# Cross attention with folded value and output weights, four heads a slot, in a two-layer transformer kernel on Trainium2

## The chip, the cores and the metric

The kernel runs on one core of one Trainium2 chip. The metric is the time of one execution in device microseconds (us). Everything is float32. The engines are TensorE (PE, matrix products and transposes), VectorE (DVE), ScalarE (ACT), GpSimdE (POOL) and SyncE (SP), which issues most transfers.

## The reference, cut to what matters

Two transformer layers work on x of 4 samples, 512 positions, 128 features, with a context of 154 positions and 96 features. Each has a self attention, a cross attention to the context and an MLP, each behind a layer norm and added to x. Layer 0 has 16 heads of 8 features, layer 1 has 16 heads of 64. The change concerns layer 1, whose attention is

```
def _attn(xq, xc, Wq, Wk, Wv, Wo, bo):
    q = (xq @ Wq).reshape(B, N, HEADS, D_HEAD)
    k = (xc @ Wk).reshape(B, S, HEADS, D_HEAD)
    v = (xc @ Wv).reshape(B, S, HEADS, D_HEAD)
    scores = jnp.einsum('bnhd,bshd->bhns', q, k) * scale
    attn = jax.nn.softmax(scores, axis=-1)
    out = jnp.einsum('bhns,bshd->bnhd', attn, v).reshape(B, N, HEADS * D_HEAD)
    return out @ Wo + bo
x = _attn(_ln(x, g1, b1), _ln(x, g1, b1), Wq1, Wk1, Wv1, Wo1, bo1) + x
x = _attn(_ln(x, g2, b2), context, Wq2, Wk2, Wv2, Wo2, bo2) + x
x = _geglu_ff(_ln(x, g3, b3), Wp, bp, Wf, bf) + x
```

## The kernel before

Every engine's program is written out by hand from one timetable of numbered steps g, which `timetable()` works out when the kernel is built. In each step an engine does its share in a fixed order and waits on semaphores for what it needs of the others. PE's order in a step is: the scores of slot g, the transposes of slot g-3, the jobs of half-step 2g, one values product, the jobs of half-step 2g+1.

Layer 1's attentions are *runs*, one for each attention and sample, in the order of the list `RUNS`: (2, q) is the self attention of sample q, (3, q) its cross attention. A run is cut into *slots*, one a step. In a self run a slot is one pair of heads (64 + 64 rows of q and k) and one tile of 128 queries, so a pair has four slots. In a cross run a slot is one pair and two tiles, so a pair has two slots. In a slot PE makes the scores (L876) into two of four banks `ps_a`, DVE takes the row maxima (L1239), ACT the exponentials (L998 in self runs, L1001 in cross runs), DVE sums and normalises (L1250 to L1258), PE transposes the probabilities (L891 in self runs, L900 in cross runs) into `ps_b`, and ACT copies them to `p_t` (L1018, L1023). The values (L917) follow behind a pair's last slot, one key tile a step: both heads of the pair at once, each 64 output rows of the one bank `ps_o`. A cross run has two key tiles, of 128 and of 26 keys. DVE copies each pair's output to the ring `o_t` (L1291).

*Jobs* are everything else that goes through the one bank `ps_g`: q, k and v of the next pair (L707, L715), the four output products `y` of a run with Wo (L779, one for each query tile, eight matmuls over the pairs), the layer norm's transposes `ln` (L686), the MLP's `gate` and `lin` (L796) and `out` (L721). A job waits until the one before it was taken from the bank, by ACT for q, v and `ln`, by DVE for the others. Only the MLP of sample 3, the last, has the four banks of `ps_a` besides.

A sample's cross run can start only when its self run's `y` was added to x and normalised (`ready` in `second_layer`). Where that is later than the run before ends, the timetable delays the run's start; the steps between are called held slots. Where a cross run follows a self run, two steps are left without scores in any case. With the order of before seven slots are held ahead of (3, 2) and nineteen ahead of (3, 3).

In the shapes of the profile a float32 product stands as two recorded passes.

## Time and profile before

| | us |
|---|---|
| median of three runs | 1309.98 |
| lowest and highest | 1309.29, 1314.49 |
| the profiled execution | 1306.38 |
| its span on the core | 1304.6 |
| PE busy | 1199.0 |
| DVE busy | 862.3 |
| ACT busy | 825.1 |

The busy times are of the profiled execution. Layer 0 takes the first 423 us of the span and isn't touched by the change; the first scores of layer 1 start there. In a timeline each line is a group of like instructions, with the start in us, the time to the end of the group, engine, line, operation, tiles and shape; in brackets stands the idle time of the engine before it and what ended it. Ends of matmuls overlap the starts of the next ones, so what a group costs PE is the distance from its start to the next group's.

### The profile page before, as it was taken

How to read it: one execution, taken by the hardware profiler on the slowest of the kernel's cores; microseconds unless marked ns; L12 is line 12 of the kernel's file. 1: busy time of each engine (PE TensorE's matmuls, PEld its weight loads, DVE VectorE, ACT ScalarE, POOL GpSimd, SP SyncE). 2: the span in 40 equal slices, each digit the busy share in tenths (PEclk: the TensorE clock that was granted, in tenths of full speed). 3: DMA queues.
4: the chain of work that ended last, by engine and by line, in shares of the span. 5: the costliest groups of instructions: out<-in, count | busy, mean ns of one | idle time of the engine just before them, and what ended most of it. 6: DMA issues, size and time to landing. Idle time of an engine off the chain costs nothing.

```text
span 1304.6 us, 21412 instructions
## 1 busy us (share of the span) xinstructions
PE 1199.0 (92%) x7792; PEld 605.4 (46%) x7792; DVE 862.3 (66%) x1796; ACT 825.1 (63%) x1802; POOL 105.9 (8%) x169
## 2 busy tenths in 40 slices
PE   4799999999788899999999999899989999997996
PEld 2344444444434444445445645345645355354544
DVE  4788888756453577766676777566667766662673
ACT  3377777777565666775776576667546756761661
POOL 6110110211021010000000000000000000000000
PEclk9899999999898999999999999999999999999799
DMA  3312131132100000000000000000000000000000
GB/s 99 93 30 65 42 100 32 50 81 74 46 3 2 1 1 1 1 1 1 1 1 1 2 1 1 1 9 1 1 1 2 1 10 1 1 9 1 1 1 9
DMA packets 17488, 25.32 MB, mean 19 GB/s; under 512 B 5353, under 2 KB 9449, under 8 KB 16873
## 3 DMA queue, kind: packets, MB, share of 16 engines
q1 hardware_dynamic: 15912, 22.13, 6.5%
q0 software_dynamic: 1472, 1.82, 0.5%
q8 instruction: 64, 1.05, 0.3%
q14 instruction: 40, 0.32, 0.1%
HBM read 7.85 MB, written 1.05 MB: 7 GB/s over the span
## 4 chain that ended last, share of the span: by engine, by line
PE 77%; ACT 9%; DVE 9%; issue 3%; POOL 1%; DMA 1%; SPq 0%; ACTq 0%; DVEq 0%; POOLq 0%
PE ps_o L917 13%; PE ps_a L876 13%; PE ps_g L707 9%; PE ps_b L891 7%; PE ps_o L854 5%; PE ps_g L779 5%; PE ps_g L715 4%; PE ps_g L796 4%; PE ps_b L817 3%; PE ps_b L900 3%; PE ps_g L721 3%; ACT p_t L975 3%; PE ps_a L834 3%; DVE neg L1228 2%; PE ps_a L817 1%
## 5 line engine op out<-in xcount | busy, mean ns | idle before, releaser
L975 ACT ACTIVATE p_t<-ps_a 128x512 f32<-128x512 f32 (+1 forms) x384 | 207.7, 594 | 105.2 <-PE ps_a L834 101.9
L1239 DVE TENSOR_REDUCE neg_max<-ps_a 128x2 f32<-128x1024 f32 (+1 forms) x192 | 206.8, 1077 | 34.3 <-PE ps_a L876 33.1
L1018 ACT ACTIVATE p_t<-ps_b 128x512 f32<-128x512 f32 x256 | 139.0, 597 | 141.1 <-PE ps_b L891 139.9
L917 PE MATMUL ps_o<-p_t,v 128*64 128x512 f32 x768 | 206.3, 617 | 2.7 <-DVE o_t L1291 2.7
L876 PE MATMUL ps_a<-k,q 64*128 64x512 f32 (+1 forms) x1024 | 199.3, 488 | 1.2 <-ACT p L998 0.7
L998 ACT ACTIVATE p<-ps_a,neg_max 128x512 f32<-128x512 f32 x256 | 173.7, 689 | 7.8 <-DVE neg_max L1239 7.8
L891 PEld LDWEIGHTS ps_b<-ident_r,p_r 128*128 128x128 f32 x1024 | 94.9, 141 | 97.3 <-issue 72.3
L854 PE MATMUL ps_o<-p_t,v 128*32 128x256 f32 x1536 | 124.2, 396 | 7.3 <-issue 6.6
L707 PE MATMUL ps_g<-h_t,w 128*128 128x512 f32 x216 | 125.5, 664 | 4.8 <-DVE q_parts L1182 2.4
L876 PEld LDWEIGHTS ps_a<-k,q 64*128 64x128 f32 x1024 | 77.1, 191 | 105.0 <-issue 76.8
L1228 DVE TENSOR_REDUCE neg<-ps_b 128x1 f32<-128x512 f32 x171 | 112.3, 684 | 14.2 <-PE ps_b L817 13.4
L1250 DVE TENSOR_SCALAR p<-p,r_sum 128x512 f32<-128x512 f32 x256 | 118.2, 504 | 4.6
L891 PE MATMUL ps_b<-ident_r,p_r 128*128 128x128 f32 x1024 | 113.0, 255 | 0.3 <-ACT p_t L1018 0.3
L1023 ACT ACTIVATE p_t<-ps_b 128x512 f32<-128x512 f32 (+1 forms) x128 | 68.0, 585 | 64.5 <-PE ps_b L900 63.8
L817 PE MATMUL ps_b<-k,q 64*128 64x512 f32 (+1 forms) x341 | 102.1, 421 | 4.9 <-DVE neg L1228 2.9
L658 POOL TENSOR_TENSOR rstd<-var_eps,minus_half 128x4 f32<-128x4 f32 x24 | 24.6, 1027 | 883.6 <-DVE var_eps L1202 883.5
L834 PE MATMUL ps_a<-q,k 64*128 64x512 f32 x384 | 89.8, 426 | 0.1
L1291 DVE COPY o_t<-ps_o 128x512 f32<-128x512 f32 x64 | 44.2, 690 | 65.7 <-PE ps_o L917 65.6
L1001 ACT ACTIVATE p<-ps_a,neg_max 128x154 f32<-128x154 f32 x256 | 77.5, 383 | 5.7 <-DVE neg_max L1239 5.2
L817 PEld LDWEIGHTS ps_b<-k,q 64*128 64x128 f32 x341 | 47.1, 192 | 60.7 <-issue 40.8
L917 PEld LDWEIGHTS ps_o<-p_t,v 128*64 128x64 f32 x768 | 38.7, 135 | 75.4 <-issue 60.4
L779 PEld LDWEIGHTS ps_g<-w,o_t 128*128 128x128 f32 x512 | 59.6, 191 | 28.0 <-ACT v L1048 11.2
(101 smaller groups left out, 1521.0 us busy)
## 6 DMA issues: line engine op xcount, KB each, us to landing
q<-q_parts SPq DMA_DIRECT2D x128, 64.0 KB, 2.1
k<-k_parts SPq DMA_DIRECT2D x64, 64.0 KB, 2.0
w<-wimg_dram SPq DMA_DIRECT2D x2, 1088.0 KB, 5.6
w<-wimg_dram SPq DMA_DIRECT2D x2, 1024.0 KB, 5.4
k<-k_parts SPq DMA_DIRECT2D x64, 19.2 KB, 1.8
xs<-x_dram POOLq DMA_DIRECT2D x4, 256.0 KB, 4.4
out_dram<-xs SPq DMA_DIRECT2D x4, 256.0 KB, 2.2
w<-wimg_dram SPq DMA_DIRECT2D x1, 836.0 KB, 4.9
```

The source lines that it names most:

```text
L707: return pe.matmul(ps_g[:, 0:nk], W(f"w{kind}{a}", 128 * s, 128 * s + 128, rows), src[:, 0:nk], start=True, stop=True)
L817: last = pe.matmul(bank_max(n)[:, nk * v:nk * v + nk], q0[r % 2][64 * e:64 * e + 64, 2 * g4 + pp, 128 * t:128 * t + 128], k0[r % 2][64 * e ...
L834: pe.matmul(ps_a[:, n % 3, :], k0[r % 2][64 * e:64 * e + 64, 2 * g4 + pp, 128 * kt:128 * kt + 128], q0[r % 2][64 * e:64 * e + 64, 2 * g4 + ...
L854: last = pe.matmul(ps_o[32 * j:32 * j + 32, cols], v0[:, r % 2, kt, 4 * g4 + j, :], p_t[:, n % NPT, j, cols], start=kt == 0 and half == 0, ...
L876: last = pe.matmul(ps_a[:, 2 * (n % 2) + e, nk * t:nk * t + nk], q1[64 * e:64 * e + 64, par, cols], k1[64 * e:64 * e + 64, par, 0:nk], sta ...
L891: last = pe.transpose(ps_b[:, e, 128 * kt:128 * kt + 128].bitcast(F32R), p_r[:, n % NP, e, 128 * kt:128 * kt + 128], ident_r[:])
L917: last = pe.matmul(ps_o[row:row + 64, :], v1[:, at % NV, kt, row:row + 64], p_t[:, 2 * (at % 2) + e, kt, :], start=kt == 0, stop=kt == til ...
L975: act.activation(p_t[0:kn, m % NPT, 2 * pp + e, :], ps_a[0:kn, n % 3, :], ACT.Exp).then_inc(exp0_done[e], 1)
L998: last = act.activation(part, bank, ACT.Exp, bias=minus_max, scale=1.0, accum_out=row_sum[:, n % NR, e, t:t + 1])
L1018: act.activation(p_t[:, 2 * (at % 2) + half, :, cols], ps_b[:, half, :].rearrange("k (n q) -> k n q", n=4), ACT.Copy).then_inc(pt_copied, 1)
L1228: dve.tensor_reduce(neg0[:, m % 2, u, e, pp:pp + 1], bank_max(n), AX.X, ALU.max, negate=True).then_inc(max0_done[e], 1)
L1239: dve.tensor_reduce(neg_max[:, n % NR, :, 0:tu], ps_a[:, banks, 0:tu * nk].rearrange("q e (t k) -> q e t k", t=tu), AX.X, ALU.max, negate= ...
```

## The change

Per head, attn @ v @ Wo is the same as attn @ (context @ (Wv Wo)). The kernel after makes Wv Wo of layer 1's cross attention on the chip once (four `fold` jobs in the first self run, kept where layer 0's weights were), and v is then context @ (Wv Wo) with 128 columns a head. The outputs of all 16 heads are summed in the bank `ps_o` by accumulation. One copy `y_t`, four transposes and one addition replace eight copies and the four output products of a cross run.

A slot of a cross run is now four heads (two pairs) and one query tile, and a *unit* of four heads has four slots: as many slots in all as before. Each head's 26 last keys are written to 32 columns of their own, the four heads' together are one more transpose, and one more values product takes them for all four heads; their v comes from one job `x` a run. Normalising writes them there by a second multiplication. The run order puts self 3 before cross 1, and no run is delayed.

```diff
-    ("wq3", INNER), ("wk3", INNER), ("wv3", INNER), ("wo3", INNER), ("bo3", 128),
+    ("wq3", INNER), ("wk3", INNER), ("wv3", 8 * C), ("wo3", INNER), ("bo3", 128),
...
-RUNS = [(a, q) for a in range(2) for q in range(NQ)] + [(2, 0), (2, 1), (3, 0), (2, 2), (3, 1), (3, 2), (2, 3), (3, 3)]
+RUNS = [(a, q) for a in range(2) for q in range(NQ)] + [(2, 0), (2, 1), (3, 0), (2, 2), (2, 3), (3, 1), (3, 2), (3, 3)]
...
+def pairs_of(r):
+    return 1 if is_own(r) else 2
+def units(r):
+    return PAIRS // pairs_of(r)
+def unit_index(r, u):
+    return sum(units(x) for x in range(FIRST_1, r)) + u
...
+def outputs_before(r, u):
+    return sum(units(x) if is_own(x) else 1 for x in range(FIRST_1, r)) + (u if is_own(r) else 0)
+def own_outputs(r, u):
+    return sum(units(x) for x in range(FIRST_1, r) if is_own(x)) + u
...
+            def first_jobs(u):
+                return [("q", r, u, pp) for pp in range(pairs_of(r))] + [("k", r, u)]
...
+            if not is_own(r):
+                jobs[2 * (start[r] + 7) + 1] = ("x", r)
+            for u in range(units(r)):
+                x = 2 * (start[r] + QT * u)
+                for job in (first_jobs(u + 1) if u + 1 < units(r) else []) + [("v", r, u)]:
+                    jobs[x] = job
+                    x += 2
...
+        at = start[FIRST_1] + 28
+        for half in range(2):
+            for e in range(2):
+                at = place(at, ("fold", e, half))
...
+            at = start[r] + QT * (units(r) + 1) + LAG_C + 1
+            for t in range(QT if is_own(r) else 1):
                 at = place(at, ("y", r, t))
...
-        NV, NO = 3, 14
-        NP, NR = 5, 8
+        NV, NO = 3, 12
+        NP, NR = 4, 8
...
+        KP, TAILS = 160, 384
+        w_fold = w[0:C, AT["wq0"][0]:AT["wq0"][0] + 16 * 128]
```

The products and the transposes on PE (`fold_product`, `tail_product` and the folded branch of `v_product` are called from `product` for the jobs `fold`, `x` and `v`):

```diff
+                if r >= FIRST_1 and kind == "k" and not is_own(r):
+                    for pp in range(2):
+                        col = 128 * (2 * u + pp)
+                        last = pe.matmul(ps_g[:, KP * pp:KP * pp + nk], W("wk3", col, col + 128, rows), src[:, 0:nk],
+                                         start=True, stop=True)
+                    return last
...
+                if layer == 1 and not own:
+                    return pe.matmul(ps_g[:], src[:, 0:128], w_fold[:, 512 * u:512 * u + 512], start=True, stop=True)
...
+            def tail_product(r):
+                src = source(r, "v")[1]
+                for u in range(4):
+                    for j in range(4):
+                        last = pe.matmul(ps_g[32 * j:32 * j + 32, 128 * u:128 * u + 128], src[:, 128:KP],
+                                         w_fold[:, 512 * u + 128 * j:512 * u + 128 * j + 128], start=True, stop=True)
+                return last
+            def fold_product(e, half):
+                for i in range(4):
+                    pair = 4 * half + i
+                    last = pe.matmul(ps_g[0:C, 128 * i:128 * i + 128],
+                                     W("wv3", C * pair, C * pair + C)[64 * e:64 * e + 64],
+                                     W("wo3", 128 * pair, 128 * pair + 128)[64 * e:64 * e + 64], start=True, stop=True)
                 return last
...
                 elif kind == "y" and job[1] >= FIRST_1:
-                    r, t = job[1:]
-                    pe.wait_ge(o_copied, pair_index(r, PAIRS - 1) + 1)
-                    for s in range(PAIRS):
-                        last = pe.matmul(ps_g[:, 0:128], o_t[:, pair_index(r, s) % NO, 128 * t:128 * t + 128],
-                                         W(f"wo{RUNS[r][0]}", 128 * s, 128 * s + 128), start=s == 0, stop=s == PAIRS - 1)
+                    pe.wait_ge(o_copied, outputs_before(job[1], 0) + 1)
+                    for t in range(QT):
+                        last = pe.transpose(ps_g[:, 128 * t:128 * t + 128].bitcast(F32R),
+                                            y_t_r[:, 128 * t:128 * t + 128], ident_r[:])
...
                     for e in range(2):
-                        for kt, (k_, kn) in enumerate(KT[False]):
-                            for t in range(2):
-                                last = pe.transpose(ps_b[0:kn, e, 256 * kt + 128 * t:256 * kt + 128 * t + 128].bitcast(F32R),
-                                                    p_r[:, n % NP, e, SK * t + k_:SK * t + k_ + kn], ident_r[:])
-                        last.then_inc(pt_filled, 1)
-            def values(r, s, kt):
-                at = pair_index(r, s)
-                tiles = len(KT[is_own(r)])
+                        for pp in range(2):
+                            j = 2 * e + pp
+                            last = pe.transpose(ps_b[:, 0, 128 * j:128 * j + 128].bitcast(F32R),
+                                                p_r[:, n % NP, e, KP * pp:KP * pp + 128], ident_r[:])
+                    last.then_inc(pt_filled, 1)
+                    pe.transpose(ps_b[:, 1, 0:128].bitcast(F32R), p_r[:, n % NP, 0, TAILS:TAILS + 128],
+                                 ident_r[:]).then_inc(pt_filled, 1)
...
+                    if outputs_before(r, u) > 0 and (is_own(r) or u == 0):
+                        pe.wait_ge(o_copied, outputs_before(r, u))
+                if is_own(r):
+                    for e in range(2):
+                        row = 64 * e
+                        last = pe.matmul(ps_o[row:row + 64, :], v1[:, at % NV, kt, row:row + 64],
+                                         p_t[:, 2 * par + e, kt, :], start=kt == 0, stop=kt == QT - 1)
+                else:
+                    last = pe.matmul(ps_o[:], v1[:, at % NV, kt, :], p_t[:, 2 * par, kt, :],
+                                     start=kt == 0 and u == 0, stop=False)
+                    if kt == QT - 1:
+                        if u == 0:
+                            wait_taken(pe, ("x", r))
+                        last = pe.matmul(ps_o[:], v1_tail[:, u, :], p_t[:, 2 * par + 1, 0, :], start=False,
+                                         stop=u == units(r) - 1)
+                if kt == QT - 1:
                     last.then_inc(o_filled, 1)
```

Normalising and the output's copy on DVE:

```diff
-                    part = p[:, n % NP, :, 0:2 * SK].rearrange("q e (t k) -> q e t k", t=2)
+                    part = p[:, n % NP, :, 0:2 * KP].rearrange("q e (p k) -> q e p k", p=2)[:, :, :, 0:SK]
                     dve.tensor_reduce(row_sum[:, n % NR], part, AX.X, ALU.add).then_inc(sums_done, 1)
...
-                    last = dve.tensor_tensor(part, part, r_sum[:, n % NR, :, :, None].to_broadcast([128, 2, 2, SK]),
-                                             ALU.mult)
+                    scale = r_sum[:, n % NR, :, :, None]
+                    dve.tensor_tensor(part[:, :, :, 0:128], part[:, :, :, 0:128], scale.to_broadcast([128, 2, 2, 128]),
+                                      ALU.mult)
+                    tails = p[:, n % NP, 0, TAILS:TAILS + 128].rearrange("q (e p k) -> q e p k", e=2, p=2)
+                    last = dve.tensor_tensor(tails[:, :, :, 0:SK - 128], part[:, :, :, 128:SK],
+                                             scale.to_broadcast([128, 2, 2, SK - 128]), ALU.mult)
                 last.then_inc(probs_ready, 1)
...
+                            wait_filled(dve, ("y", reader, QT - 1))
+                        dve.tensor_copy(o_t[:, n % NO, :], ps_o[:]).then_inc(o_copied, 1)
+                    else:
+                        before = [x for x in range(FIRST_1, r) if not is_own(x)]
+                        if before:
+                            wait_filled(dve, ("y", before[-1], 0))
+                        dve.tensor_copy(y_t[:], ps_o[:]).then_inc(o_copied, 1)
```

How the instructions stand now. First the PE inside sample 3's cross run, before, one pair from its first values product on (`c_t` is the context, `h_t` the normalised sample; 64x512 x2 are two heads side by side):

```order
L917 MATMUL ps_o<-p_t,v_55 64x512 x2
L876 MATMUL ps_a<-k_54,q_53 128x154 x4
L900 MATMUL ps_b<-ident_r,p_r 128x128 x2
L900 MATMUL ps_b<-ident_r,p_r 26x128 x2
...
L707 MATMUL ps_g<-h_t,w 128x512
L917 MATMUL ps_o<-p_t,v_55 64x512 x2
L707 MATMUL ps_g<-c_t,w 128x154
```

After, a q step, a k step and a v step of a unit in sample 2's cross run (L738 is q, L734 k, L746 v, L990 the values, L995 the tail product, L965 and L969 the transposes):

```order
L738 MATMUL ps_g<-h_t,w 128x512
L990 MATMUL ps_o<-p_t,v_55 128x512
L940 MATMUL ps_a<-k_54,q_53 128x154 x4
L965 MATMUL ps_b<-ident_r,p_r 128x128 x4
L969 MATMUL ps_b<-ident_r,p_r 128x128
...
L734 MATMUL ps_g<-c_t,w 128x154 x2
L990 MATMUL ps_o<-p_t,v_55 128x512
L995 MATMUL ps_o<-p_t,v_tail 128x512
...
L746 MATMUL ps_g<-w,c_t 128x512
L990 MATMUL ps_o<-p_t,v_55 128x512
```

The values stand right behind q, k or v with 128x512, one head each; the 26-column transposes are gone.

Second, the PE behind the last scores of sample 3's self run, before (L779 is the output product, L686 the norm's transposes, L707 q and k of the last cross run):

```order
L891 MATMUL ps_b<-ident_r,p_r 128x128 x8
L917 MATMUL ps_o<-p_t,v_55 64x512 x10
L779 MATMUL ps_g<-w,o_t 128x128 x32
L686 MATMUL ps_g<-ident,xn 128x128 x4
L707 MATMUL ps_g<-h_t,w 128x512
L707 MATMUL ps_g<-c_t,w 128x154
L876 MATMUL ps_a<-k_54,q_53 128x154 x4
```

After, at the same place, where sample 1's cross run begins (L986 are values of the self run; L738 is q, L734 k, L940 the scores, L965 and L969 the transposes and L746 v of the cross run):

```order
L738 MATMUL ps_g<-h_t,w 128x512
L986 MATMUL ps_o<-p_t,v_55 64x512 x2
...
L734 MATMUL ps_g<-c_t,w 128x154 x2
...
L940 MATMUL ps_a<-k_54,q_53 128x154 x4
L965 MATMUL ps_b<-ident_r,p_r 128x128 x4
L969 MATMUL ps_b<-ident_r,p_r 128x128
L746 MATMUL ps_g<-w,c_t 128x512
L986 MATMUL ps_o<-p_t,v_55 64x512 x2
```

The cross run's jobs and scores now stand between the self run's last values, and no norm stands between the runs.

Third, the PE's end, before, from the last transposes on (L796 and L721 are the MLP of sample 3):

```order
L900 MATMUL ps_b<-ident_r,p_r 128x128 x2
L900 MATMUL ps_b<-ident_r,p_r 26x128 x2
L917 MATMUL ps_o<-p_t,v_55 64x512 x6
L779 MATMUL ps_g<-w,o_t 128x128 x32
L686 MATMUL ps_g<-ident,xn 128x128 x4
L796 MATMUL ps_g<-h_t,w 128x512
L796 MATMUL ps_a<-h_t,w 128x512 x3
L796 MATMUL ps_g<-h_t,w 128x512
L796 MATMUL ps_a<-h_t,w 128x512 x3
L721 MATMUL ps_g<-w,hidden 128x128 x16
```

After, from the last transposes on (L860 are gate and linear products, here of sample 2's MLP, L771 its output products, L843 the transposes of the last cross run's output, L710 the last norm's):

```order
L965 MATMUL ps_b<-ident_r,p_r 128x128 x4
L969 MATMUL ps_b<-ident_r,p_r 128x128
L860 MATMUL ps_g<-h_t,w 128x512
L990 MATMUL ps_o<-p_t,v_55 128x512
...
L860 MATMUL ps_g<-h_t,w 128x512 x2
...
L990 MATMUL ps_o<-p_t,v_55 128x512
L995 MATMUL ps_o<-p_t,v_tail 128x512
L860 MATMUL ps_g<-h_t,w 128x512
L771 MATMUL ps_g<-w,hidden 128x128 x16
L843 MATMUL ps_g<-ident_r,y_t_r 128x128 x4
L710 MATMUL ps_g<-ident,xn 128x128 x4
```

Sample 2's MLP now stands between the last transposes and the last norm, and its products alternate with the values of the last unit. Behind the last row the MLP of sample 3 follows as before.

## Rows read from the trace of the kernel before

**Rows 1.** Busy us of each engine (share) xinstructions, from the page.
```profile
PE 1199.0 (92%) x7792; PEld 605.4 (46%) x7792; DVE 862.3 (66%) x1796; ACT 825.1 (63%) x1802; POOL 105.9 (8%) x169
```

**Rows 2.** PE's timeline, a pair of a cross run (start, us, ...).
```profile
699.74 1.07 PE L707 MATMUL ps_g<-h_t,w 128*128 128x512 f32 x2
700.74 1.08 PE L917 MATMUL ps_o<-p_t,v 128*64 128x512 f32 x4
701.75 0.53 PE L707 MATMUL ps_g<-c_t,w 96*128 96x154 f32 x2
702.21 0.80 PE L876 MATMUL ps_a<-k,q 64*128 64x154 f32 x8
702.93 0.76 PE L900 MATMUL ps_b<-ident_r,p_r 128*128 128x128 f32 x8
703.53 0.66 PE L715 MATMUL ps_g<-w,c_t 96*128 96x128 f32 x4
...
706.45 1.07 PE L707 MATMUL ps_g<-h_t,w 128*128 128x512 f32 x2
```

**Rows 3.** PE's timeline, a self run: transposes and q.
```profile
644.58 0.88 PE L891 MATMUL ps_b<-ident_r,p_r 128*128 128x128 f32 x8
645.29 1.09 PE L707 MATMUL ps_g<-h_t,w 128*128 128x512 f32 x2
```

**Rows 4.** PE's timeline, the last MLP: products back to back.
```profile
1291.05 1.02 PE L796 MATMUL ps_g<-h_t,w 128*128 128x512 f32 x2
1291.90 2.74 PE L796 MATMUL ps_a<-h_t,w 128*128 128x512 f32 x6
```

**Rows 5.** PE's timeline, an output product and the scores behind.
```profile
977.75 2.05 PE L779 MATMUL ps_g<-w,o_t 128*128 128x128 f32 x16 [0.99 <-ACT v L1048]
979.73 0.79 PE L876 MATMUL ps_a<-k,q 64*128 64x154 f32 x8
```

**Rows 6.** Lines by form: layer 0's values (busy us, mean ns).
```profile
L854 PE MATMUL ps_o<-p_t,v 128*32 128x256 f32 x1536 | 124.2, 396 | 7.3 <-issue 6.6 <-ACT o_ext L984 0.5
```

**Rows 7.** Windows: us, PE busy (count), granted clock, DMA share, GB/s.
```profile
944.00:980.00 36.00, 29.53 (x209) 1.00 0.00 1
1036.00:1046.00 10.00, 7.00 (x39) 1.00 0.00 0
1132.00:1140.00 8.00, 5.50 (x30) 1.00 0.00 0
1174.00:1226.00 52.00, 40.39 (x206) 0.77 0.00 1
1258.00:1304.60 46.60, 31.39 (x184) 0.96 0.02 6
```

**Rows 8.** DVE's timeline, one slot of the last cross run.
```profile
1258.58 0.79 DVE L1254 TENSOR_REDUCE row_sum<-p 128x4 f32<-128x616 f32 x1
...
1261.04 0.78 DVE L1254 TENSOR_REDUCE row_sum<-p 128x4 f32<-128x616 f32 x1
```

**Rows 9.** Timeline of all engines, from the last scores on.
```profile
1257.86 0.79 PE L876 MATMUL ps_a<-k,q 64*128 64x154 f32 x8
...
1265.49 0.73 PE L900 MATMUL ps_b<-ident_r,p_r 128*128 128x128 f32 x8 [0.30 <-ACT p_t L1023]
...
1280.30 0.29 DVE L1147 TENSOR_TENSOR xs<-ps_g,xs 128x128 f32<-128x128 f32 x1 [2.14 <-PE ps_g L779]
...
1284.51 0.63 PE L686 MATMUL ps_g<-ident,xn 128*128 128x128 f32 x4 [4.25 <-DVE xn L1211]
...
1292.03 1.91 ACT L1095 ACTIVATE hidden<-hidden 128x2048 f32<-128x2048 f32 x1 [4.78 <-DVE hidden L1107]
...
1294.05 0.75 DVE L1113 SCALAR_TENSOR_TENSOR hidden<-ps_g,w,hidden 128x512 f32<-128x512 f32 x1 [2.05 <-ACT hidden L1095]
```

**Rows 10.** PE's timeline, where the last cross run starts.
```profile
1199.21 0.63 PE L686 MATMUL ps_g<-ident,xn 128*128 128x128 f32 x4 [4.25 <-DVE xn L1211]
1200.80 2.04 PE L707 MATMUL ps_g<-h_t,w 128*128 128x512 f32 x2 [0.96 <-ACT h_t L1053]
```

226 lines of the change are left out of this document (119 added, 107 removed).

## The prediction

> **What bounds the kernel now.** I read the busy lines first: TensorE (PE) is busy 92% of the span, VectorE (DVE) 66% and ScalarE (ACT) 63% [rows 1]. Then I went through the PE's timeline stage by stage. In a cross run of the second layer one pair of heads, that is two slots, repeats every 6.71 us without a gap, from the q product at 699.74 to the next at 706.45 [rows 2]. The starts of its groups follow one another, so the distance between two starts is what a group costs the PE: q 1.00, values 1.01, k 0.46, four score matmuls 0.72, eight transposes 0.60. So inside slots only PE work counts. The other views show where that isn't so. The windows [rows 7] find idle PE in 944 to 980 (36.00 us, 29.53 busy), in 1174 to 1226 (52.00, 40.39 busy, and a granted clock of 0.77 of full speed), around the Gelus at 1036 and 1132 (3.0 and 2.5 idle), and in the tail. The first two are the held slots: a cross run whose sample isn't normalised yet.
>
> **The change, term by term.** The sum is made on the profiled execution (1306.38 us, span 1304.6); the median of the runs is 1309.98, 3.6 higher. I subtract from the median.
>
> *Slots of the cross runs.* Before, four heads are two pairs, 2 x 6.71 = 13.42 us for 512 queries [rows 2]. After, a unit of four slots has 16 score matmuls, as before, 4 x 0.72 = 2.9. Its transposes are 20 full ones instead of 32, of which half were 26 columns wide; eight full ones take 0.71, from 644.58 to 645.29 [rows 3], so 20 take 1.8. It has two q, one v, four values and one tail product, all 512 columns on the full array, and two short k. Back to back such a product takes 0.85 (1291.05 to 1291.90) [rows 4], beside a group of another shape 1.00 to 1.01 [rows 2]. Eight products are so 6.8 to 8.1, and the two k, 154 of 512 columns each, 0.85 x 154/512 = 0.26 to 0.46 apiece. The unit is 12.0 at the one end, which forgets that each step still ends in a change of shape before the scores, and 2.9 + 1.8 + 8.1 + 0.9 = 13.7 at the other. The order shows the values right behind q, k or v in the same shape and only the scores differing, so half of the eight get the low price: I take 13.1. Times 16 units: **-5** (from -11 to +5; the low end counts four changes of 0.15 per unit).
>
> A rule speaks against this part. The values before are 64 columns wide and two heads share the array: two matmuls for 1.01 us [rows 2]. The Trainium skill, "TensorE: Matmul & The Clock Gate", Part 3, says that packing outputs of few columns beside one another is what makes small products cheap; the fold gives that up, one head now fills all 128 columns. By the rule alone values would go from 4 x 1.01 to 8 full products, +4 per unit and +64 in all. The row says why it isn't so here: a pair paid a second full 1.01 for its 26 last keys, and the change puts those of four heads into one product, so 4.04 becomes five products, 4.3 to 5.05. That is in the 13.1.
>
> *Output products.* Each cross run ended in four groups of eight matmuls on Wo at 1.98 each (977.75 to 979.73) [rows 5]: 16 groups, 31.7. They become four transposes a run, 4 x 0.09, with a change of shape 0.5. New is the product for the tails, 16 matmuls of 32 columns, each recorded as two passes of 128: layer 0's of the same width and 256 columns take 124.2/1536 = 0.081 a pass [rows 6], so 32 passes take 1.3 (half price for half the columns) to 2.6. I take 1.4. 4 x 1.9 = 7.6: **-24** (-19 to -25).
>
> *The fold.* 16 matmuls of 128 columns, 32 passes, at 1.98/16 a pass [rows 5] 4.0, and four changes of shape: **+4.6** (0 if they fell into idle PE, but the order puts them in full slots of the first self run; 6 with ACT's four copies).
>
> *Held slots.* With the order self 3 before cross 1, every cross run follows another run and its sample is normalised long before; the timetable has no held slot. Gone are 6.5 us idle in 944 to 980 and 11.6 in 1174 to 1226, and there the low clock: 0.23 x 52.00 = 12 us of clock lost, of which the share that was busy counts, about 10 [rows 7]. **-28** (-18 if half comes back as waits that I don't see).
>
> *The last two MLPs.* Before, sample 2's MLP lay in the last self run; now its cross run is next to last, and its MLP runs after the last scores, where nothing hides it. From the slots go eight products at about 1.05, two groups at 1.98, the transposes (0.6) and a Gelu wait of 2.5 [rows 5, 7]: -15.5. The tail, last scores to end, was 46.7 us (1257.86 to 1304.6) [rows 9]. After, from the last scores: the last transposes came 7.6 us behind (1265.49) [rows 9]; DVE now also applies a norm there, so 9.2. Then four gate products through one bank, each 0.86 on PE, 0.75 on DVE [rows 9] and some 0.25 between, 1.85 a round with a value product in the pause: gates done at 17.3; Gelu 1.9 [rows 9], 19.3; four linear rounds and the tail's value products, 26.4; two output groups with their additions 31.5; transposes and addition of the last cross run 32.8; then, as before, 3.9 from the end of the addition (1280.59) to the transposes of the last norm (1284.51) and 20.1 from there to the end [rows 9]: 56.8. +10. Together **-5.5** (-10 to +5).
>
> *Gelu of sample 1* leaves a self run (3.0 idle) [rows 7] for a cross run with shorter steps: **+1** (0 to +3). DVE's extra: normalising a slot becomes two multiplications. A slot costs DVE 2.46 us (1258.58 to 1261.04) [rows 8]; a short addition costs it 0.29 (1280.30) [rows 9], so 2.5 to 2.75. Per unit at most 11.0 and a k copy, under the 13.1 of the PE: hidden; if that cover went it would cost 16 times what lies above 13.1. It no longer copies the output of every pair. The smaller ring of probabilities (four buffers, not five) is freed by transposes two steps earlier: nothing.
>
> Sum: -5 - 24 + 4.6 - 28 - 5.5 + 1 = -57. **1309.98 - 57 = 1253 us.**
>
> **Rivals.**
> *DVE paces the cross runs.* If the second multiplication costs what the first does (another 0.7) and the strided reads a little more, a slot is 3.3 and a unit with its copy 13.7, and in the last run the MLP's additions come on top: 16 x 0.6 + 8 = +18, **1271**. For it: at 2.46 of 6.71/2 = 3.36 us a slot DVE has little room already, and norm statistics come in bursts. Against it: 104 elements cost little next to 512, and the runs of before with the same load show no gap [rows 2].
> *The tail at the lower clock.* Sample 2's MLP leaves the PE with pauses. Before, after an idle time of 4.25 us, q took 2.04 us at 1200.80 instead of 1.07 [rows 10], the level of 1.2 GHz instead of 2.4. If that happens at the gates of sample 2, some 17 us of work double, partly under waits: +15, **1268**. Against it: the pauses that I count there are about 1 us, and 1258 to 1304.6 with 15 us idle was granted 0.96 [rows 7]. The Trainium skill, the same page, "HAM oscillation", says that idle gaps bring the array back to half rate; by it the last norm's pause costs what it cost before.
> *Waits come back.* If the cross runs wait for their norms after all, or the four-head slots wait for copies as 977.75 did (0.99 behind ACT) [rows 5], up to 28 us return: **1281**. The extreme of it, with the first two terms eaten too, is no change.
> *Slower.* The same low clock, but through whole cross runs: one starts behind a pause, its steps stay stretched as in 1200 to 1224, and the level holds. A run's 52 us double. The gain of 57 is gone from 1.1 runs on; with the last two it is 1253 + 104 = **1357**. For it: that stretch stayed low for about 24 us (0.77 over 52.00 us) although PE worked [rows 7]. Against it: no cross run now begins behind a pause, and the clock in slots was 1.00 even behind 3.0 us idle [rows 7].
>
> **How the numbers follow.** Forecast (1240 to 1264) 0.70; DVE 0.12; tail clock 0.07; waits 0.05, of which 0.02 end within 0.5%; no net change for other reasons 0.01; slower 0.03; faster than 1240 0.02. A measurement here tells about 0.5% from no change. Range: all terms at their ends would give 1236 and 1292, but they don't hang together; as independent errors (10, 5, 1.4, 10, 10.5 and 2 up, 6, 1, 4.6, 4.5 and 1 down, squares added) they give 18 up and 9 down, 1244 to 1271. DVE and the tail clock take the upper end to 1276; the lower is 1238, since products of one shape may follow one another closer than I count in every unit at once. Faster 0.94, same 0.03, slower 0.03.
>
> **What would show it.** A unit of four heads every 13.1 us on PE in a cross run, values behind q at 0.86 to 0.9; no idle PE between the last self run and the cross run behind it, and granted clock 1.0 there; one group of transposes for a cross run's output; a tail of about 57 us from the last scores. I am wrong if PE waits for DVE's normalising inside cross slots, if the unit is longer than 13.7, or if the clock falls before the last norm.

## The result, and the profile after

| | before | changed |
|---|---|---|
| median of four runs, us | 1309.64 | 1246.61 |
| lowest and highest | 1309.29, 1314.49 | 1244.57, 1247.48 |
| the profiled execution, its span | 1306.38, 1304.6 | 1247.46, 1245.6 |

The ratio is 0.9508, with a 95% interval of 0.9482 to 0.9534: 63 us faster, where 57 were forecast (1253 us).

The busy lines of the changed kernel's page: engine, busy us (share of the span), instructions.

```profile
PE 1160.6 (93%) x7328; PEld 578.1 (46%) x7328; DVE 849.1 (68%) x1808; ACT 809.4 (65%) x1788; POOL 106.1 (9%) x169
```

PE lost 38 us of work against [rows 1] and the span 59, so some 21 us of PE's idle time are gone too. The windows by stage: length, busy us and count of PE, PEld, DVE, ACT and POOL, granted clock of TensorE, DMA share, GB/s.

```profile
760.00:1000.00 240.00, 238.18 (x1254) 110.94 (x1250) 159.78 (x306) 168.43 (x390) 4.59 (x4) 0.99 0.01 2
1000.00:1060.00 60.00, 60.00 (x409) 35.66 (x409) 43.88 (x96) 39.84 (x108) 1.02 (x1) 1.00 0.00 1
1060.00:1120.00 60.00, 60.00 (x372) 34.48 (x371) 53.81 (x119) 43.23 (x124) 3.55 (x3) 1.00 0.00 1
1120.00:1190.00 70.00, 63.47 (x355) 35.50 (x353) 49.63 (x106) 40.74 (x108) 1.02 (x1) 0.95 0.02 5
1190.00:1245.60 55.60, 38.80 (x136) 21.08 (x136) 21.11 (x43) 8.99 (x12) 3.56 (x3) 0.88 0.03 10
```

The two stretches with held slots in [rows 7] have no counterpart: from 1000 to 1120, the end of the last self run and two cross runs, PE is busy all the time at full clock (1.00, that is 2.4 GHz). Nearly all that is left idle lies in the last cross run and behind it, and there the clock is below 1.00 (the 0.99 of the first window is 1.82 us of idle PE at 828, behind the Gelu of sample 0, and the low clock after it).

PE's timeline, one unit of four heads in a cross run (start us, length, engine, line, operation, tiles, shape):

```profile
1065.90 1.09 PE L738 MATMUL ps_g<-h_t,w 128*128 128x512 f32 x2
1066.83 1.02 PE L990 MATMUL ps_o<-p_t,v 128*128 128x512 f32 x2
1067.78 0.79 PE L940 MATMUL ps_a<-k,q 64*128 64x154 f32 x8
1068.51 0.54 PE L965 MATMUL ps_b<-ident_r,p_r 128*128 128x128 f32 x4
...
1072.02 0.76 PE L734 MATMUL ps_g<-c_t,w 96*128 96x154 f32 x4
1072.61 1.02 PE L990 MATMUL ps_o<-p_t,v 128*128 128x512 f32 x2
1073.48 1.02 PE L995 MATMUL ps_o<-p_t,v_tail 128*128 128x512 f32 x2
1074.43 0.79 PE L940 MATMUL ps_a<-k,q 64*128 64x154 f32 x8
...
1078.67 0.66 PE L738 MATMUL ps_g<-h_t,w 128*128 128x512 f32 x1
```

From q to the next unit's q are 12.77 us, where [rows 2] give 13.42 for four heads. And the job for the tails and the four transposes that stand for a cross run's output, with what follows each:

```profile
1090.26 1.08 PE L757 MATMUL ps_g<-w,c_t 96*32 96x128 f32 x32
1091.27 0.80 PE L940 MATMUL ps_a<-k,q 64*128 64x154 f32 x8
...
1094.23 0.53 PE L843 MATMUL ps_g<-ident_r,y_t_r 128*128 128x128 f32 x4
1094.70 0.79 PE L940 MATMUL ps_a<-k,q 64*128 64x154 f32 x8
```

They cost 1.01 and 0.47, so 5.9 us in four runs for the 31.7 of the output products of [rows 5].

**Where the time went, run by run.** For each run the table has the distance from its first scores on PE to the first scores of the next run, in us, read from the traces; for cross 3 it goes to the end of its last scores, and the tail from there to the span's end. The columns on the right are experiments, told below.

| | before | changed | old order | half width | wider maxima | no Gelu 1 | short filling | four banks and filling |
|---|---|---|---|---|---|---|---|---|
| self 0 | 136.3 | 138.1 | 138.2 | 138.1 | 138.1 | 138.2 | 138.2 | 138.2 |
| self 1 | 126.5 | 125.7 | 125.7 | 125.7 | 125.7 | 125.7 | 125.7 | 125.7 |
| cross 0 | 61.4 | 59.6 | 59.6 | 61.6 | 60.1 | 59.6 | 59.6 | 59.6 |
| self 2 | 142.9 | 131.7 | 130.8 | 131.1 | 132.4 | 131.8 | 130.1 | 131.7 |
| self 3 | 178.4 | 124.1 | 175.5 | 124.1 | 124.1 | 124.1 | 124.1 | 124.1 |
| cross 1 | 74.6 | 60.3 | 70.1 | 62.3 | 60.7 | 60.3 | 60.3 | 60.3 |
| cross 2 | 61.5 | 53.2 | 57.2 | 55.8 | 55.0 | 53.2 | 53.2 | 53.2 |
| cross 3 | 53.8 | 67.5 | 43.6 | 69.9 | 68.3 | 61.2 | 66.2 | 67.5 |
| tail | 45.9 | 60.3 | 40.5 | 61.9 | 62.1 | 58.4 | 55.7 | 52.0 |

Same rows agree to 0.1 between kernels where nothing was touched (self 1, self 3), so this table tells more than the medians, whose ratios have intervals of some ±0.0025, or ±3 us, so that a difference of two has some ±4.5. Self 2 and cross 3 also occur with 1.3 to 1.6 less in kernels that don't touch them. That is the granted clock: behind the same wait of 1.8 us in self 2 it stands at 0.50 for 3.4 us in the changed kernel's trace (830.1 to 833.6) and not at all with the short filling, and behind the same wait of 3.68 us in cross 3 for 6.8 us and 3.4 us. Differences to the changed kernel below are differences of the ratios times 1310.

### The profile page after: what moved, and what is told of

It is laid out like the page before. It is cut to its first block, busy times and chain, and to the rows that moved or that the text cites. A ratio compares the mean times of both kernels' runs of the same rounds, so it can differ in the third digit from the quotient of the medians.

```text
span 1245.6 us, 20356 instructions
## 1 busy us (share of the span) xinstructions
PE 1160.6 (93%) x7328; PEld 578.1 (46%) x7328; DVE 849.1 (68%) x1808; ACT 809.4 (65%) x1788; POOL 106.1 (9%) x169
## 3 DMA queue, kind: packets, MB, share of 16 engines
q0 software_dynamic: 1472, 1.82, 0.5%
## 4 chain that ended last, share of the span: by engine, by line
PE 79%; DVE 9%; ACT 7%; issue 3%; POOL 1%; DMA 1%; SPq 0%; ACTq 0%; DVEq 0%; POOLq 0%
PE ps_a L940 14%; PE ps_o L986 10%; PE ps_g L738 8%; PE ps_b L956 8%; PE ps_o L918 5%; PE ps_o L990 4%; PE ps_g L860 3%; PE ps_b L881 3%; PE ps_g L771 3%; PE ps_g L748 3%; ACT p_t L1053 3%; PE ps_a L898 3%; PE ps_g L838 2%; DVE neg L1319 2%; PE ps_b L965 2%
## 5 line engine op out<-in xcount | busy, mean ns | idle before, releaser
L1098 ACT ACTIVATE p_t<-ps_b 128x512 f32<-128x512 f32 x320 | 177.5, 597 | 165.2 <-PE ps_b L956 112.0
L940 PE MATMUL ps_a<-k,q 64*128 64x512 f32 (+1 forms) x1024 | 196.8, 480 | 2.6 <-ACT p L1077 2.6
L986 PE MATMUL ps_o<-p_t,v 128*64 128x512 f32 x512 | 138.8, 621 | 0.0
L940 PEld LDWEIGHTS ps_a<-k,q 64*128 64x128 f32 x1024 | 75.9, 186 | 120.8 <-issue 103.2
L738 PE MATMUL ps_g<-h_t,w 128*128 128x512 f32 x216 | 123.4, 654 | 3.9 <-DVE q_parts L1273 2.4
L990 PE MATMUL ps_o<-p_t,v 128*128 128x512 f32 x128 | 66.8, 603 | 0.0
L881 PE MATMUL ps_a<-k,q 64*128 64x512 f32 (+1 forms) x171 | 65.3, 423 | 1.2 <-DVE neg L1319 1.2
L1319 DVE TENSOR_REDUCE neg<-ps_a 128x1 f32<-128x512 f32 x85 | 58.2, 685 | 7.7 <-PE ps_a L881 7.2
L860 PE MATMUL ps_g<-h_t,w 128*128 128x512 f32 x84 | 48.6, 662 | 12.2 <-ACT q L1116 4.4
```

Source lines behind the costliest of these rows:

```text
L738: return pe.matmul(ps_g[:, 0:nk], W(f"w{kind}{a}", col, col + 128, rows), src[:, 0:nk], start=True, stop=True)
L881: last = pe.matmul(bank_max(n)[:, nk * v:nk * v + nk], q0[r % 2][64 * e:64 * e + 64, 2 * g4 + pp, 128 * t:128 * t + 128], k0[r % 2][64 * e ...
L940: last = pe.matmul(ps_a[:, 2 * (n % 2) + e, nk * pp:nk * pp + nk], q1[64 * e:64 * e + 64, par, pp, 128 * i:128 * i + 128], k1[64 * e:64 * ...
L986: last = pe.matmul(ps_o[row:row + 64, :], v1[:, at % NV, kt, row:row + 64], p_t[:, 2 * par + e, kt, :], start=kt == 0, stop=kt == QT - 1)
L1098: act.activation(p_t[:, 2 * par + half, :, cols], ps_b[:, half, :].rearrange("k (n q) -> k n q", n=4), ACT.Copy).then_inc(pt_copied, 1)
L1319: dve.tensor_reduce(neg0[:, m % 2, u, e, pp:pp + 1], bank_max(n), AX.X, ALU.max, negate=True).then_inc(max0_done[e], 1)
```

## The experiments

**The order alone, taken back.** One line of the changed kernel:

```diff
-RUNS = ... [(2, 0), (2, 1), (3, 0), (2, 2), (2, 3), (3, 1), (3, 2), (3, 3)]
+RUNS = ... [(2, 0), (2, 1), (3, 0), (2, 2), (3, 1), (3, 2), (2, 3), (3, 3)]
```

> The changed kernel with one line put back: the run order of before (cross run of sample 0 third from... self 2, cross 1, cross 2, self 3, cross 3), so that the held slots return; fold, banks and units stay as changed. Theory (the order is a term of its own, worth about 28 us through the slots held for a late sample, and the rest of the gain, some 35 us, is the fold and the single bank): 1246.6 + 28 = 1274, range 1268 to 1282, and the trace shows long PE waits on the way into the late runs. Rival (most of the gain is the order): 1290 or more. Rival (the order is worth nothing, since the held slots were idle time that something else would use): 1250 or less.

Measured: 1265.29 us, ratio 0.9658 (0.9630 to 0.9686), 20 us above the changed kernel and below the range that I expected. The order is a term of its own, but worth less than the 28 forecast, and the rest of the change worth more: 45 us on the old order, where its terms in the prediction sum to 24. The held slots are back (PE's timeline, with the idle time of the engine and what ended it in brackets):

```profile
1163.46 2.05 PE L838 MATMUL ps_g<-w,o_t 128*128 128x128 f32 x16 [0.38 <-DVE xs L1227]
1169.76 1.09 PE L710 MATMUL ps_g<-ident,xn 128*128 128x128 f32 x4 [4.24 <-DVE xn L1302]
1171.81 2.05 PE L738 MATMUL ps_g<-h_t,w 128*128 128x512 f32 x2 [0.96 <-ACT h_t L1133]
...
1179.50 1.40 PE L940 MATMUL ps_a<-k,q 64*128 64x154 f32 x8 [0.80 <-DVE k L1247]
...
1182.77 0.80 PE L940 MATMUL ps_a<-k,q 64*128 64x154 f32 x8
```

The wait of 4.24 and the q product at 2.05 are those of [rows 10]. But the scores are at their full speed again (0.80) from 1182.77 on, 13 us after the wait, where before the low clock lasted 24 us, from 1200.3 to 1224.2. By the table the last cross run is 10.2 us shorter than before although its order and its held slots are the same.

**The kernel before with the clock kept up.** This prices that low clock. The filling goes in front of the transposes for which PE waited 4.25:

```diff
+FILL = {("ln", 4, 3): 30}
...
+                for _ in range(FILL.get(job, 0)):
+                    pe.matmul(ps_o[:, 0:128], ident[:], ident[:], start=True, stop=True)
```

> The kernel before with PE filled, at the held slots alone: 30 products of 128 columns whose result nobody reads (some 3.8 us by the 0.128 of the output products) ahead of the transposes of sample 3's layer norm in front of its cross run, where PE waited 4.25 us. The result is the same. The question is why the old order cost the changed kernel 18.7 us and not the 28 forecast. Theory (some 9 us of the 28 were the low clock of 1199 to 1222 in the cross run behind the held slots, which the shorter unit leaves sooner; the wait itself is the rest): with the clock kept up the last cross run, 53.8 us from first to last scores, goes to some 47, and the time to 1310 - 7 = 1303, range 1299 to 1306. Rival (the low clock there costs little, since the run is paced by waits on ScalarE's copies of q and k): 1308 to 1311.

Measured: 1303.68 us, ratio 0.9946 (0.9929 to 0.9963), 7 us faster than before (5 to 9).

```profile
1194.79 6.86 PE L743 MATMUL ps_o<-ident 128*128 128x128 f32 x60
1201.49 0.60 PE L687 MATMUL ps_g<-ident,xn 128*128 128x128 f32 x4
1203.05 1.10 PE L708 MATMUL ps_g<-h_t,w 128*128 128x512 f32 x2 [0.96 <-ACT h_t L1056]
```

q takes 1.10 in place of the 2.04 of [rows 10], and the last cross run 46.5 us in place of 53.8, though the filling itself came out longer than the wait (6.86) and put the transposes 2.3 us off. The windows of the start of that run, in the kernel before and in this one:

```profile
1199.00:1222.00 23.00, 19.32 (x73) 11.43 (x74) 9.12 (x18) 8.30 (x23) 1.27 (x1) 0.53 0.00 0
```

```profile
1199.00:1222.00 23.00, 18.11 (x132) 12.04 (x131) 12.20 (x23) 12.36 (x34) 1.26 (x1) 1.00 0.00 1
```

So 7.3 us in that run were the clock, and not the wait. The 28 us of the held slots held these 7, and in the trace of the old order most of them are gone without the new order: 10.2 us less in the last cross run, of which the shorter units make 2.6. That the shorter units did this is not shown. Why the level came back after 13 us there and after some 24 before is open; how long the clock stays low behind one wait also differs between executions (below, and at the tail), and the old order's four executions have the same mean granted clock as the eleven of the kernel before next to them, 0.976. The new order on the kernel before was not tried.

The same trace says something of the tail. Behind the last norm's wait, which is 4.24 here, the first gate takes 2.05 and the end comes 22.9 us after the norm's transposes:

```profile
1278.20 0.63 PE L687 MATMUL ps_g<-ident,xn 128*128 128x128 f32 x4 [4.24 <-DVE xn L1214]
1279.79 2.05 PE L799 MATMUL ps_g<-h_t,w 128*128 128x512 f32 x2 [0.96 <-ACT h_t L1056]
```

In the profiled execution of the kernel before the wait is 4.25 [rows 9] and the first gate also takes 2.05, but the end comes after 20.1:

```profile
1286.09 2.05 PE L796 MATMUL ps_g<-h_t,w 128*128 128x512 f32 x2 [0.96 <-ACT h_t L1053]
```

The low clock lasted 3.4 us there (1285.6 to 1289.0), and 6.8 and once more 3.4 here. So the tail is 2.8 us longer in this trace behind the same wait (48.7 in place of 45.9), and the length of the low clock makes it.

**The change of shape.** Each product of the cross runs' values as two halves of 64 output rows:

```diff
-                    last = pe.matmul(ps_o[:], v1[:, at % NV, kt, :], p_t[:, 2 * par, kt, :],
-                                     start=kt == 0 and u == 0, stop=False)
+                    for e in range(2):
+                        row = 64 * e
+                        last = pe.matmul(ps_o[row:row + 64, :], v1[:, at % NV, kt, row:row + 64], p_t[:, 2 * par, kt, :],
+                                         start=kt == 0 and u == 0, stop=False)
```

> The changed kernel with every product of the probabilities with the folded values in the cross runs of layer two cut in two halves of 64 output rows, side by side: the same arithmetic and result, twice the instructions. 4 products of 512 columns per unit and 1 for the tails become 8 and 2, each as long in columns. Theory (PE is the bound in the cross runs, and a half-width product streams as long as a full one, some 0.21 to 0.43 us, unless two halves run at once): if halves run one after the other, 5 more products of 0.43 per unit, +2.1 per unit and +34 over 16 units; if the two halves overlap on the array, only the cost of changing shape, +0.6 per unit and +10. I take the second, 1257, range 1249 to 1264. Rival (DVE paces the cross units, PE has slack): 1247, no change.

Measured: 1254.89 us, ratio 0.9573 (0.9549 to 0.9596), 9 us slower.

```profile
1066.98 1.09 PE L738 MATMUL ps_g<-h_t,w 128*128 128x512 f32 x2
1068.01 1.08 PE L992 MATMUL ps_o<-p_t,v 128*64 128x512 f32 x4
1069.01 0.79 PE L940 MATMUL ps_a<-k,q 64*128 64x154 f32 x8
```

Four recorded passes of half width take as long as two of full width (1.00 to the scores, in place of 0.95), so the two halves do run at once; and q in front of them costs 1.03 in place of 0.93, since the shape now changes there. A unit is 0.5 to 0.65 longer, by the runs of the table. This shows that the cross runs are bound by PE, and what a change of shape costs: 0.10 between q and the values. In front of the scores, where the shape changes in both kernels, the two halves cost 0.05 more than the full product.

**The fold, twice.**

```diff
-                for i in range(4):
+                for i in [0, 1, 2, 3] * 2:
```

> The changed kernel with the fold product of Wv and Wo made twice: in each of its four jobs the eight products are issued a second time into the same places, with the same result. Theory (PE has no idle time where the fold stands, so its 4.4 us of products are paid in full): 1246.6 + 4.3 = 1251, range 1249.5 to 1252.5. Rival (the fold hides in waits of the self runs): 1246.6 within 1.

Measured: 1249.17 us, ratio 0.9527 (0.9505 to 0.9550), 2.5 us slower, less than the interval can tell and 0.3 below the range that I expected. In the trace self 0 is 2.7 and self 1 0.9 longer. The line's group in the changed kernel (duration of one in ns, lowest, median and highest; first and last start):

```profile
L764 PE MATMUL ps_g<-w x32: 269/269/347, 555.0 to 568.0; 64*96 64x128 f32 x32
```

The fold is paid, not hidden: 3.6 us by the runs' lengths. That is the price of the second products; the four changes of shape around the jobs are paid once in both kernels.

**DVE's cover.** The row maxima of the cross slots taken over more columns:

```diff
-                                  ps_a[:, banks, 0:np_ * nk].rearrange("q e (p k) -> q e p k", p=np_), AX.X, ALU.max,
+                                  ps_a[:, banks, :].rearrange("q e (p k) -> q e p k", p=np_), AX.X, ALU.max,
```

> The changed kernel with the row maxima of the cross slots of layer two taken over all 512 columns of each bank rather than 308 (the subtracted number changes, the softmax doesn't): each of the 64 maxima on DVE gets 408 elements longer, about 0.42 us by the length of the present one (793 ns for 616 elements with its fixed part). Theory (DVE's work of about 2.6 us a slot lies inside a PE slot of 3.2 and the longer chain from scores to probabilities fits the lag of the pipeline): +0 to +4, I take 1248.5; it would show as a few more waits of PE on DVE at the ends of the cross runs. Rival (DVE paces the cross units already): +0.42 x 64 = +27, 1273.

Measured: 1252.43 us, ratio 0.9555 (0.9532 to 0.9577), 6 us slower, where I expected 0 to 4, of the 27 that DVE's longer maxima sum to (the group of the cross slots, busy us and mean ns of one, was 793 ns):

```profile
L1330 DVE TENSOR_REDUCE neg_max<-ps_a 128x4 f32<-128x1024 f32 x64 | 77.9, 1217 | 3.2 <-PE ps_a L940 3.2
```

Three quarters are hidden, so DVE did not pace the cross runs. But the cover is thin, as DVE (the third figure) shows in cross 2, first in the changed kernel, then here:

```profile
1064.00:1117.00 53.00, 53.00 (x332) 30.62 (x331) 46.98 (x103) 37.67 (x109) 2.79 (x3) 1.00 0.00 1
```

```profile
1064.00:1119.00 55.00, 53.92 (x332) 30.81 (x331) 53.30 (x103) 37.42 (x109) 3.09 (x3) 1.00 0.00 1
```

46.98 of 53 us leave 6.0, or 0.38 for each of 16 slots; 0.42 more each is over it, DVE stands at 53.30 of 55, and that run is 1.8 us longer.

**The Gelu in the cross run.**

```diff
+                    if (n, q) == (5, 1):
+                        act.activation(hidden[:, 0, 0:1], hidden[:, 0, 0:1], ACT.Copy).then_inc(gelu_done, 1)
+                    else:
                         act.activation(hidden[:], hidden[:], ACT.Gelu).then_inc(gelu_done, 1)
```

> The changed kernel with the Gelu of the last MLP of sample 1 left out (a copy of one column stands in for it, so sample 1 of the output lacks its Gelu); this is the Gelu that the change moved into the last cross run. Theory (this Gelu holds up ScalarE with its table loads and so the exponentials of the cross run, and costs what PE lost in that stretch, about 4 us, part of it by the lower clock that follows): 1242.6, range 1240.5 to 1244.5. Rival (PE's loss there is due to the MLP's products and their waits on the shared bank, not to the Gelu): 1246, within 1 of the changed kernel.

Measured: 1239.18 us, ratio 0.9446 (0.9423 to 0.9469), 8 us faster, below the range that I expected; cross 3 is 6.3 shorter in the trace and the tail 1.9. The tail's part is not the Gelu's by anything that the trace shows: behind the same wait of 4.65 us ahead of the last norm the clock was low for 6.8 us here (1216.1 to 1222.9), and for 10.2 and 3.4 in the changed kernel. What the Gelu does is read from the changed kernel's timeline of ACT:

```profile
1137.72 1.28 ACT L1175 ACT_TABLE_LOAD   x1
1139.01 1.91 ACT L1175 ACTIVATE hidden<-hidden 128x2048 f32<-128x2048 f32 x1
1140.94 1.28 ACT L1080 ACT_TABLE_LOAD   x1
1142.24 1.23 ACT L1080 ACTIVATE p<-ps_a,neg_max 128x154 f32<-128x154 f32 x4
```

and of PE, with its window:

```profile
1144.66 2.07 PE L860 MATMUL ps_g<-h_t,w 128*128 128x512 f32 x2 [3.68 <-ACT q L1116]
1146.67 1.40 PE L940 MATMUL ps_a<-k,q 64*128 64x154 f32 x8
```

```profile
1139.00:1150.00 11.00, 7.32 (x27) 4.20 (x26) 4.83 (x10) 7.46 (x16) 0.00 (x0) 0.73 0.00 0
```

Two table loads and the Gelu hold ACT for 4.5 us. Behind them stands the copy of q, for which PE waits 3.68; and when PE goes on, its clock is low (2.07 for a product of 1.1, 0.73 in the window). The Trainium skill, "ScalarE: Activation LUTs", section "What ACT_TABLE_LOAD costs", gives about 1283 ns for a load, as here. The same section adds a drain of about 1380 ns for each switch, 2.66 us in all; here the two switches take 2.6 us together (4.52 from the first load to the next exponentials, less the Gelu's 1.91), so no such drain stands in this trace. Without the Gelu the same window has no wait of PE above 0.2:

```profile
1139.00:1150.00 11.00, 10.83 (x51) 5.36 (x50) 8.91 (x19) 6.52 (x19) 0.00 (x0) 1.00 0.00 1
```

**The tail: banks and clock.** Sample 2's last MLP, spread over four banks like sample 3's:

```diff
+    BANK["gate", 5, NQ - 2, _m] = BANK["lin", 5, NQ - 2, _m] = _m
```

> The changed kernel with the last MLP of sample 2 also spread over four banks, as that of sample 3 is: its gate and linear products no longer wait each for DVE to empty the one shared bank. Theory (after the last scores PE waits 0.8 us on DVE in front of most of these products; those at 1198.91, 1205.64 and 1207.61 of the changed kernel's trace make 2.5 us, and the values between them cover the others): -2.5, 1244, range 1241.5 to 1246. Rival (the place of each product in the order, two jobs a slot, sets the pace there, not the bank): no change, 1246.6.

Measured: 1243.29 us, ratio 0.9469 (0.9444 to 0.9494), 5 us faster by the medians, about as much as they can tell; in the trace the tail is 3.7 shorter. The bank sets the pace there, not the place in the order.

Then products whose result nobody reads, where PE waits:

```diff
+FILL = {("ln", 5, 3): 9, ("gate", 5, 3, 0): 2, ("out", 5, 3, 0): 4}
...
+                for _ in range(FILL.get(job, 0)):
+                    pe.matmul(ps_o[:], v1[:, 0, 0, :], p_t[:, 0, 0, :], start=True, stop=True)
```

> The changed kernel with idle time of PE filled at three places of the tail with products whose result nobody reads: 9 products of 512 columns ahead of the last layer norm's transposes (where PE waits 4.65 us), 2 ahead of the last MLP's first gate (0.96), 4 ahead of its first output product (2.28). The result is the same. Theory (the granted clock, 0.50 and 0.55 in 1220 to 1230 and 0.66 in 1235 to 1240, falls because PE had been idle before; it stays at 1.00 if PE is kept busy): the six gate and linear passes go from 4.27 to 3.3 us, the output product from 3.61 to 2.05; with the first gate some 3.5 us less in the last 23.1: 1243, range 1241.5 to 1245. Rival (the clock falls for a reason that the filling doesn't touch, or the filling delays what it stands in front of): 1246.6 or more.

Measured: 1246.40 us, ratio 0.9499 (0.9477 to 0.9521): no change, and above the range that I expected. PE's timeline in the changed kernel, from the last cross run's output on:

```profile
1217.36 0.54 PE L843 MATMUL ps_g<-ident_r,y_t_r 128*128 128x128 f32 x4 [0.52 <-DVE xs L1214]
1222.54 1.09 PE L710 MATMUL ps_g<-ident,xn 128*128 128x128 f32 x4 [4.65 <-DVE xn L1302]
1224.59 2.05 PE L860 MATMUL ps_g<-h_t,w 128*128 128x512 f32 x2 [0.96 <-ACT h_t L1133]
1226.43 4.27 PE L860 MATMUL ps_a<-h_t,w 128*128 128x512 f32 x6
...
1236.41 3.61 PE L771 MATMUL ps_g<-w,hidden 128*128 128x128 f32 x16 [2.28 <-DVE hidden L1193]
```

and with the filling:

```profile
1215.74 0.54 PE L846 MATMUL ps_g<-ident_r,y_t_r 128*128 128x128 f32 x4 [0.52 <-DVE xs L1217]
1216.12 7.96 PE L793 MATMUL ps_o<-p_t,v 128*128 128x512 f32 x18
1223.91 0.60 PE L711 MATMUL ps_g<-ident,xn 128*128 128x128 f32 x4
...
1226.93 2.74 PE L863 MATMUL ps_a<-h_t,w 128*128 128x512 f32 x6
```

The theory on the clock held: the gates' six passes take 2.74 in place of 4.27. But I had counted a product at one recorded pass, and it is two: the filling of 7.96 stands before a wait of 4.65. What the clock gave, the filling took (28.2 us from the output's transposes to the end in both).

> Both the four banks for sample 2's last MLP and the three fillings of PE in the tail, on the changed kernel. If the two are independent, their gains add: -2.5 - 3.5 = -6, 1240.6, range 1238 to 1244. If the four banks only move PE's waits to the norm that follows, the sum is less than the parts: 1243.

Measured: 1242.99 us, ratio 0.9477 (0.9455 to 0.9499): what the banks give, as the filling gives nothing yet. So the filling was cut to 5, 1 and 2 products:

> The changed kernel with the filling of PE in the tail again, now sized by what the first attempt's trace showed (a 512-column product is 0.85 us there, so that the fillings took 7.96, 1.88 and 3.60 us in front of waits of 4.65, 0.96 and 2.28): 5, 1 and 2 products, 4.3, 0.9 and 1.7 us. The result is the same. Theory (the low clock of the tail comes from PE's idle time and costs some 5 us, which the first attempt won and gave back by filling too long): from the y transposes to the end 28.2 becomes some 23.5, so 1246.6 - 4.5 = 1242, range 1240.5 to 1243.5. Rival (the clock of the tail was not what the first attempt's tail cost): 1246 or more.

Measured: 1242.12 us, ratio 0.9467 (0.9438 to 0.9495), 5 us faster by the medians, about as much as they can tell; in the trace, from the output's transposes (1212.83) to the span's end (1236.6) 23.8 us where the changed kernel takes 28.2, and the tail is 4.6 shorter.

```profile
1213.20 4.53 PE L793 MATMUL ps_o<-p_t,v 128*128 128x512 f32 x10
1218.02 0.63 PE L711 MATMUL ps_g<-ident,xn 128*128 128x128 f32 x4 [0.29 <-DVE xn L1305]
```

> The four banks for sample 2's last MLP and the short fillings together. If they are independent: 1246.6 - 3.3 - 4.5 = 1238.8, range 1236.5 to 1241; this would be the fastest version so far that computes the whole reference.

Measured: 1236.81 us, ratio 0.9429 (0.9401 to 0.9456), 10 us faster than the changed kernel, 73 faster than before, and the fastest here that computes the whole reference. The two gains add: the tail is 52.0.

**Another order.**

```diff
-RUNS = ... [(2, 0), (2, 1), (3, 0), (2, 2), (2, 3), (3, 1), (3, 2), (3, 3)]
+RUNS = ... [(2, 0), (2, 1), (2, 2), (3, 0), (2, 3), (3, 1), (3, 2), (3, 3)]
```

> As the kernel with four banks and short fillings, but with the run order self 0, self 1, self 2, cross 0, self 3, cross 1, cross 2, cross 3: as many slots, none held either, cross 0 one run later, so that the last MLP of sample 0 goes from the self run of sample 3 to the first cross run behind it. Theory (a Gelu in a cross run costs more than one in a self run, by some 3 us as the Gelu of sample 1 did): 1238.8 + 3 = 1242, range 1239 to 1245. Rival (orders without held slots are alike): 1238.8 within 1.5.

Measured: 1237.60 us, ratio 0.9442 (0.9414 to 0.9469), the same. My expectation rested on a wrong reading of the order: the Gelu of sample 0 went from one self run (821.3) to another (946.6), and never into a cross run. So it says that orders without held slots are alike, and nothing about Gelus.

## Why the prediction was right or wrong, point by point

The forecast was 6.4 us too slow and inside its range. But its terms came out less well than their sum: slots, output and fold were 8 us better than forecast, the tail and the Gelu 7 worse, and two terms overlap. That the sum lies so close is in part luck.

*Slots*, 13.1 a unit, -5: mis-sized. A unit is 12.77, which is -10.4. The eight long products came as I took them: q and v 0.93 each, values 0.87 to 0.95, the tail product 0.95, together 7.46, where four at 0.85 and four at 1.01 make 7.4. Scores and transposes take 2.9 and 1.8, as forecast. What was too dear is k: the two of a unit take 0.59 together (1072.02 to 1072.61), and I had taken the upper 0.46 for each. The low end of the term is also a slip: four changes of 0.15 on 12.0 give 12.6 a unit, which is -13 and not -11. The direction, and that packing four heads' last keys into one product outweighs the lost sharing of the array, held.

*Output products*, -24: -25.8. The job for the tails is 1.01, not 1.4. *Fold*, +4.6: 3.6 by its doubling; that it isn't hidden was right.

*Held slots*, -28: they are gone, but the step that failed is the adding of this term to the others. It held some 7 us of low clock in the last cross run (the filled kernel before), most of which the trace of the old order doesn't show either. So the order is worth 20 and the rest 45, against 32 (held slots, MLPs and Gelu together) and 24 in the prediction. Of the 45, slots, output and fold make 32.6 by what was measured here, and 7.6 lie in the last cross run. Some 3 more lie in self 2, at the Gelu of sample 0, for which the prediction had no term: before, PE waited 3.51 us there and then had the low clock for 3.4, and on the old order it waited 1.81 and had no low clock. The remainder isn't told apart. The total doesn't show this; only taking the order back did.

*The last two MLPs*: the tail from the start of the last scores, forecast at 56.8, is 61.0. Up to the last norm's transposes it went nearly as worked out (37.9 us behind the last scores, where the prediction's steps give 36.7, though its gates, four rounds of 1.85 from 9.2 on, end at 16.6 and not at 17.3). What failed is "as before, 20.1 from there to the end": it is 23.1. I took the 20.1 from one execution [rows 9], in which the granted clock was at 0.50 for 3.4 us behind that wait (this is the 0.96 in [rows 7]); in the changed kernel's trace it was there for 10.2 us (1219.3 to 1229.5, the first 3.3 still in the wait), and for 3.4 more at the output product. The kernel before itself took 22.9 in the trace with the filling, behind a wait of 4.24. So the miss is the length of the low clock, which differs from execution to execution, and not the wait's 4.65 in place of 4.25. I had cited the Trainium skill's "TensorE: Matmul & The Clock Gate", "HAM oscillation", that idle gaps bring the array back to half rate; all three traces agree, with 2.05 for the first gate. With the wait filled the same tail is 56.5 (55.7 and the 0.8 of the last scores): the rival of the low clock in the tail was real, at a third of its price and in another place, since the gates of sample 2, where I had put it, ran at 1.00 in the changed kernel's trace.

*Gelu of sample 1*, +1 (0 to +3): outside its bounds. Left out, it gives back 6.3 us in the last cross run; a Gelu in a self run stood at 2.5 to 3.0 of idle PE [rows 7]. Counted by PE's window alone, 3.7 idle and some 3 of low clock, it costs 4 more than in the self run (about 2 in an execution where the low clock lasts 3.4 us). I had priced the wait, and not the clock behind it. The trace of the kernel before had a Gelu that shows such a clock, that of sample 0 in self 2, which my rows left out (3.51 us of idle PE; window, PE, granted clock, DMA share, GB/s):

```profile
830.00:845.00 15.00, 11.49 (x43) 0.89 0.00 0
```

*DVE's second multiplication*, hidden: held. It takes 260 ns a slot; PE first waits for it at the very end of the last cross run, and the margin is 0.38 us a slot. The rival that DVE paces the cross runs fell. So did the other two: no wait for a norm came back in the slots, and low clock did not hold through a cross run.

## What to carry to other kernels

When a change takes away a wait and also shortens the work behind it, don't price the two from the same stretch: part of the stretch's loss (here 7 us of low clock behind a 4.25 us wait) may go without the wait going, and only undoing one part alone tells. Price a wait on PE together with the granted clock behind it: twice here (3.68 us at the Gelu, 4.65 at the last norm) the clock cost nearly as much as the wait. Take that price from more than one execution, since at the Gelu of sample 1 the clock stayed low for 3.4 us in one and for 10.2 in another, with the same wait. Where nothing useful can fill such a wait, products without a reader can, if they are sized by their measured length and end before the wait does.

## What was not expected of the hardware

Two half-width products of 512 columns side by side take 1.00 us to the next group and one full one 0.95, so the two halves cost one product's time. Keeping PE busy through an idle time of 4.65 us kept the granted clock at 1.00 where it had been 0.50 (1220 to 1225) and took 4.6 us off the tail, with nothing changed in the work. And the wait alone doesn't tell how long the clock stays low: it was 13.7 us in one kernel and 23.9 in another behind the same wait of 4.2 us ahead of the last cross run, and behind the same 3.68 us at the Gelu of sample 1 it was 3.4 us with the short filling, 6.8 in the changed kernel and 10.2 with the banks and the long filling, none of which touches that place. A wait of 3.00 us in the kernel before (1041.6) brought no low clock, and one of 1.82 in the changed kernel (828.3) did.
